# GpSimd's queue in the expert stage: each tile's weight fetch moved behind that tile's gathers

**Profiler page.** One profiled execution on the slowest core, in us unless ns is written; L12 is line 12 of the kernel. 1 busy time (PEld: TensorE's weight loads), 2 busy tenths in 40 slices (PEclk: granted clock), 3 DMA queues, 4 the chain that ended last, 5 costly groups with the idle time before them and its releaser, 6 DMA issues. The chain is left out here.

```text
span 1425.3 us, 17683 instructions
## 1 busy us (share of the span) xinstructions
PE 1029.5 (72%) x4475; PEld 795.5 (56%) x4475; DVE 985.1 (69%) x2645; ACT 825.2 (58%) x1537; POOL 533.1 (37%) x529
## 2 busy tenths in 40 slices
PE   1784668576887888874187778898988945378851
PEld 1663457324766666663166666677986834256631
DVE  7565868893555556542377773977888877489978
ACT  3784767104766677753144443977788746367754
POOL 1354600006555555642777750111123103144424
PEclk9997955556999999987589999999999975599975
DMA  4595012005666667674233210000000000032202
GB/s 187 192 321 194 0 46 63 12 0 180 190 178 179 198 199 202 202 146 98 82 109 96 64 36 0 1 0 1 1 1 1 1 3 1 4 93 75 65 32 89
DMA packets 70099, 126.18 MB, mean 89 GB/s; under 512 B 14512, under 2 KB 51904, under 8 KB 62208
## 3 DMA queue, kind: packets, MB, share of 16 engines
q0 software_dynamic: 17008, 66.08, 16.6%
q1 hardware_dynamic: 53008, 59.14, 12.8%
HBM read 89.80 MB, written 35.39 MB: 88 GB/s over the span
## 5 line engine op out<-in xcount | busy, mean ns | idle before, releaser
L863 POOL DMA_INDIRECT e_xt<-token_rows,slot_token x156 | 155.8, 999 | 189.5 <-POOLq L90 141.7
L943 DVE TENSOR_TENSOR e_hL<-e_hf,e_hH 128x512 fp32r<-128x512 f32 x156 | 107.9, 691 | 107.6 <-ACT e_hH L901 106.3
L1418 ACT ACTIVATE g_gates<-bank,lb 128x512 f32<-128x512 f32 (+1 forms) x252 | 141.4, 645 | 59.2 <-PE bank L260 55.5
L1394 POOL CAST g_xsL<-HL 128x512 fp32r<-128x512 f32 (+1 forms) x56 | 48.9, 876 | 244.6 <-PE bank L260 175.7
L1093 POOL DMA_INDIRECT f_y<-slot_rows,pos x128 | 124.4, 972 | 39.0 <-issue 39.0
L897 ACT ACTIVATE e_hf<-bank,e_bias 128x512 f32<-128x512 f32 x156 | 107.5, 689 | 36.6 <-PE bank L260 24.2
L887 ACT ACTIVATE e_xH<-bank 128x512 fp32r<-128x512 f32 x39 | 23.3, 598 | 131.2 <-PE bank L977 131.2
L258 PE MATMUL bank<-g_xsH,lwL 128*128 128x512 f32 (+1 forms) x204 | 75.3, 369 | 19.9 <-ACT g_xsH L1427 18.1
L1766 POOL TENSOR_TENSOR i_wL<-i_raw,i_wH 128x512 fp32r<-128x512 f32 x32 | 52.6, 1643 | 78.7 <-DVE i_wH L1807 44.4
L901 ACT ACTIVATE e_hH<-bank,e_bias 128x512 fp32r<-128x512 f32 x117 | 79.7, 681 | 0.0
L977 PE MATMUL bank<-ident,e_xt 128*128 128x128 f32 x156 | 28.2, 309 | 66.2 <-DMA e_xt<-token_rows,slot_token 66.2
(11 more groups left out here) (355 smaller groups left out, 3349.0 us busy)
## 6 DMA issues: line engine op xcount, KB each, us to landing
e_w<-split_parts POOLq DMA_DIRECT2D x39, 1024.0 KB, 5.3
split_parts<-b_parts SPq DMA_DIRECT2D x16, 1024.0 KB, 5.0
slot_rows<-e_yt SPq DMA_DIRECT2D x39, 256.0 KB, 4.1
b_raw<-in_tosplit SPq DMA_DIRECT2D x16, 512.0 KB, 5.9
i_raw<-in_hw SPq DMA_DIRECT2D x64, 128.0 KB, 2.1
XT<-in_x_tm SPq DMA_DIRECT2D x4, 1024.0 KB, 8.0
token_rows<-d_xt SPq DMA_DIRECT2D x16, 256.0 KB, 2.3
out_x<-j_o SPq DMA_DIRECT2D x16, 256.0 KB, 2.0
```

Source lines behind the costliest of these rows:

```text
L863: pool.indirect_dma_start(out=xt[:, j % XR, k, :], out_offset=None, in_=xs, in_offset=bass.IndirectOffsetOnAxis(ap=res.slot_token[:, c:c + ...
L943: dve.tensor_tensor(hL[:, c % R, :], hf[:, c % 2, :], hH[:, c % R, :].bitcast(F32), ALU.subtract).then_inc(lod, 1)
L1394: pool.tensor_copy(w.shaped(xsL[:, v % XR, 0:w.n]), w.tokens(res.HL, g, c, s).bitcast(F32))\
L1418: ins = act.activation(gates[:, k % GR, gate, 0:w.n], ps[4 * u + gate][:, 0:w.n], ACT.Tanh if gate == 2 else ACT.Sigmoid, bias=res.lb[:, o ...
```

**Timings so far.**

- median of three runs: 1420.32 us (1417.25 to 1422.06)
- the profiled execution: time, and span: 1426.94 us, 1425.3 us
- TensorE busy, of the span: 1029.5 us (72%)
- expert stage, start of the first gather and of the last matmuls with weights: 323.1 and about 665 us
- a weight fetch, issue to landing, median and longest: 5.3 and 7.9 us
- 345 to 380 us: busy time of TensorE, VectorE, ScalarE, GpSimd: 30.74, 20.78, 24.99, 21.64 of 35 us
- the same stretch: granted TensorE clock, DMA share, rate: 0.95, 0.68, 198 GB/s
- 415 to 450 us: granted TensorE clock, DMA share, rate: 0.85, 0.57, 157 GB/s

**Computes.**

```python
def _L0_ffn_ref(x, Wg, bg, W1, b1, W2, b2):
    ...
    topk_scores, topk_idx = jax.lax.top_k(gate_scores, K)          # K = 2, E = 8
    topk_probs = jax.nn.softmax(topk_scores, axis=-1)
    combine = jnp.sum(topk_probs[..., None] * jax.nn.one_hot(topk_idx, E, dtype=x.dtype), axis=-2)
    out = jnp.zeros_like(x)
    for e in range(E):
        h = jax.nn.relu(jnp.einsum('bsd,hd->bsh', x, W1[e]) + b1[e])
        y = jnp.einsum('bsh,dh->bsd', h, W2[e]) + b2[e]
        out = out + combine[..., e:e + 1] * y
    return out
```

**Change tried.** The loop that fills GpSimd's queue now issues the gathers of tile j and then the weights of tile j. Before, the weights of tiles 0 and 1 stood behind the gathers of tile 0, and from then on the weights of tile j + 1 behind the gathers of tile j. The rings keep their sizes (`WR = 3`, `XR = 4`), and every wait is as it was.

```diff
-            gather(0)
-            for j in range(WR - 1):
+            for j in range(NT):
+                gather(j)
                 weights(j)
-            for j in range(1, NT):
-                gather(j)
-                if j + 1 < NT:
-                    weights(j + 1)
```

**Forecast.** The prediction took GpSimd's rhythm of 6.4 us per tile as the limit. Minus 66 us of waits, plus about 10 that stay, minus about 5 for the clock gave some 61 us less: 1359 us, between 1338 and 1384.

**Effect.** New time over old: 0.9647, so faster.

| | before | changed |
|---|---|---|
| median | 1421.19 us (1417.25 to 1432.15) | 1372.54 us (1367.51 to 1378.23) |
| the profiled execution: time, and span | 1426.94 us, 1425.3 us | 1371.64 us, 1370.0 us |
| weight fetch, issue to landing, median and longest | 5.3, 7.9 us | 5.9, 15.0 us |
| store of a tile's result, issue to landing, median and longest | 4.1, 10.1 us | 4.4, 26.4 us |

The ratio of the changed kernel to the one before is 0.9647, with a 95% interval of 0.9581 to 0.9713: 48.7 us less by the medians.

The account below looks back on a forecast made before the run.

Parts of the forecast that it names:

- the cycle that the forecast read: Expert stage before: fetch at 447.10 us, four gathers, next fetch at 453.50; TensorE took 8.4 us per tile, 1.8 waiting.
- the forecast's 6.4 us of lead: GpSimd's queue: gathers one place ahead of their weights leave one tile earlier, gaining about 6.4 us.
- The loop: Expert stage: gathers stand behind their tile's weights, which wait for TensorE's slot; waits of 66.2 us (TensorE) and 88.9 us (GpSimd).
- The limit after it: Expert stage after the change: GpSimd's rhythm limits, 39 tiles of 6.4 us are 250 us, against about 336 today.
- GpSimd's rhythm: GpSimd's queue in the expert stage: claimed to need 6.4 us per tile, almost equal to TensorE's own work.
- The waits that go: TensorE's waits for gathered tokens in the expert stage: minus 66 us, with about 10 us that stay.
- irregular landings: Part of the about 10 us of waits said to stay, together with the start and GpSimd now in step.
- the usual lateness: Gathered tokens in the expert stage: claimed to arrive 1.8 us late per tile, against about 6.4 us of lead gained.
- The clock: TensorE in the expert stage: fewer stretches at the low clock behind a stall, minus about 5 us.
- The sum: Whole kernel: minus 66 us, plus about 10, minus about 5, some 61 us less, 1359 us.
- The way to end slower: Expert stage: weights share DMA engines with gathers, landings 2 us later per tile, 78 us over forecast, 1437 us; slower 0.04.

**Why the change made the kernel faster, and where the forecast's sum was off.**

**The main cause.** Before, a tile's gathers stood in GpSimd's queue behind a weight fetch that waited for TensorE to free one of three slots; TensorE then waited for those gathers, 66.2 us in the expert stage. The change sets the gathers one place ahead, so that they leave one tile earlier. TensorE's wait for tokens fell to 16.6 us and the kernel from 1421.19 to 1372.54 us (ratio 0.9647, 0.9581 to 0.9713). In the cycle that the forecast read, a tile's first gather left at 447.97 us, 4.9 us before TensorE was ready to turn that tile; in most tiles of the changed kernel it left 11.3 us before, which is the forecast's 6.4 us of lead. It is the lead that counts: the old order with a fourth weight slot, which frees the same gathers one tile earlier and leaves them behind their weights, took 1371.26 us. With the changed order and the gathers held until the slot was free, the kernel took 1403.32 us and the waits were back at 52.1 us. The Trainium skill states in "DMA: Bandwidth & Descriptors", section "Anatomy of one DMA — SWDGE (gpsimd) path", that a semaphore wait of a DMA is served on the issuing sequencer and not by the DMA engines. The trace agrees: before, GpSimd idled 8.71 us in front of one fetch, and the gathers, whose own buffers had long been free, followed 0.30 us behind it.

**The loop: right. The limit after it: the right size, but the wrong engine.** The forecast named the loop (gathers behind a fetch, the fetch behind a slot, the slot behind TensorE), and the two kernels just named, with the fourth slot and with the held gathers, bear it out. It then read from one cycle that GpSimd needs 6.4 us per tile, as much as TensorE's own work, and that GpSimd's rhythm would set the pace. The 6.4 us are TensorE's. Where slots were free, at the start of the changed kernel's stage, GpSimd's fetches left 5.7 us apart:

```profile
328.11 0.64 POOL L854 DMA_DIRECT2D e_w<-split_parts  x1
...
333.80 0.61 POOL L854 DMA_DIRECT2D e_w<-split_parts  x1
...
339.55 0.60 POOL L854 DMA_DIRECT2D e_w<-split_parts  x1
```

From the sixth tile on, nearly every fetch of the changed kernel starts 0.65 us after the end of the matmul that frees its slot, in tiles where the profile names a wait and in those where it shows 0.45 us of "issue" alone; in the kernel before it was so from the fourth tile on, in the cycle that was read too. So GpSimd follows TensorE. From 450 to 555 us of the changed kernel TensorE was busy for 105.00 of 105 us at the full clock. The number was right because GpSimd, with 5.7 us, is the faster of the two.

**The waits that go: too many were counted.** The forecast took away all 66 us and kept 10 for the start, irregular landings and GpSimd's rhythm together, 56 net. But the start alone is 10.7 us; another 5.9 us of waits for tokens stayed, and 16.5 us of waits for VectorE's low parts were new. With 3.5 us at the first weights and the last result, which stand in both kernels, TensorE's idle time from the first turn of tokens on fell only from 60.1 to 27.2 us, by 32.9. This step failed because "irregular landings" was a remainder without a cause. It has one: empty slots all gather token row 0, and such gathers are slow (1.15 to 1.51 us per packet in four tiles of nothing else, against 0.17 to 0.25 us in two full tiles). They clogged the DMA engines until the store of a result took 26.4 us, ScalarE waited 18.26 us for its buffer and TensorE 13.82 us behind it. With distinct rows for the empty slots the changed kernel took 1346.32 us, 26 us less, and TensorE waited for nothing between the stage's first tile and its last result. The sign was in the trace of before: after the stage's first wait the six longest for tokens (3.43 to 7.32 us) were all for tiles with empty slots, while the usual lateness was the 1.8 us that the forecast took.

**The clock: too small.** The forecast gave 5 us for stretches at the low clock behind a stall. The same 1248 matmuls took 278.2 us before and 258.9 us after, 19.4 us less, at a mean granted clock of 0.90 and 0.95. Behind the longer stalls of before, a matmul of 512 columns came every 0.43 us (the low level, 1.2 GHz) instead of every 0.23 (2.4 GHz): from the stage's third tile on, the records of the granted clock show eleven stretches at the low level, 54.6 us in sum, and two in the changed kernel, 20.5 us. TensorE was busy for 42.0 us of the former and for 7.7 us of the latter. As a matmul takes nearly twice as long there, half of the difference, 17 us, is an estimate of what they cost, and the busy time fell by 19.4. A stall cost itself and, where the clock fell, the slow stretch behind it.

**The sum.** The two errors have opposite signs: 32.9 instead of 56 us of waits, 19.4 instead of 5 us of clock, together 52.3 of the stage against 61. The medians moved by 48.7 us. The time of 1372.54 us lies in the range of 1338 to 1384, 13.5 us above the value named; that the two errors offset each other in part is luck.

**The way to end slower: it was there, but small.** The forecast named weights that share the DMA engines with the gathers ahead of them and land 2 us later per tile. Their median landing went from 5.3 to 5.9 us, the longest from 7.9 to 15.0 us, and TensorE waited for weights once, 2.8 us at the start: by the order of its work they are needed more than a tile after the slot comes free.

**Left open.** With no lead, the changed order still gained 18 us over the old one. Its gathers left 0.77 us after the slot came free and those of the old order, behind the fetch, 1.52 us after it; 0.75 us in each of 23 waits would be 17 us, as an estimate, which leaves little for the megabyte of weights, but the two were not separated by a run. Why many reads of one row are slow was not tried either, only that they are.

**What to carry to other kernels.**

In a queue that goes in order, ask of every wait what stands behind it and does not need it: a transfer with a free buffer behind a transfer without one is delayed by the wait and lands when it is already late. Either set it ahead, or give the waiting one another slot; here both gave the same 49 to 50 us. Before a period is taken for an engine's own, look for a stretch where nothing holds it: GpSimd's 6.4 us were TensorE's, and its own were 5.7. And look at where padding points: indices that all name one row cost 22 us of the kernel before and 26 us of the changed one, and spreading them took three more small operations of VectorE and one table of constants.

**What the runs showed of the hardware.**

- Gathers that read one row over and over are slow: 1.02 to 1.51 us per packet in tiles of 512 equal indices, against 0.20 to 0.26 us for the same tiles with distinct indices, in both orders of the queue. While the last four of them ran in the changed kernel, the DMA engines counted as busy for 0.93 of the time and moved 142 GB/s; with distinct rows the same tiles' stretch showed 0.82 and 253 GB/s. The transfers of another queue were late as well: a store of SyncE's queue took 26.4 us, with a median of 4.4, and with distinct rows none took more than 6.3.
- The Trainium skill, "HBM Reference", section "Latency", names 0.2 us for an average access and 2 us at high load. The packets of ordinary gathers here (0.17 to 0.25 us in the mean) lie near the first figure; those of the repeated row lie between the two in the mean (1.02 to 1.51 us), and one in tile 37 of the changed kernel, with 3.2 us, above the second. A packet is not one access, so this is a likeness and no proof.
- A stall of TensorE can cost more than its length: with 32.9 us less idle time, the same 1248 matmuls took 19.4 us less busy time, at a mean granted clock of 0.95 instead of 0.90.
